# A gated convolution's complex sums and determinant moved from VectorE to TensorE, with logits scaled in place

## What was changed

Real and imaginary part of the own products are no longer formed by VectorE: TensorE multiplies the four products by the identity or its negative and accumulates them in PSUM (`complex_sum`). Trace minus determinant is formed in the same way, ahead of the other work of a turn, and its Ln on ScalarE moves from the start of a turn to the end of the one before. The forget gate times the power goes into SBUF. VectorE writes the scaled logits straight to where they stay, without ScalarE's copy that added the expert bias; the bias is added to the eight largest alone. The first two gates wait for ScalarE's exponential and only the third for VectorE's clamp.

```diff
+            def complex_sum(products, done):
+                for half, w, v, first in ((re, negated, 1, True), (re, ident, 0, False), (im, ident, 2, True), (im, ident, 3, False)):
+                    mm = nc.tensor.matmul(big[:, :, half], w[:, :], products[v], start=first, stop=not first)
+                mm.then_inc(s[done], 1)
+
             def gates(st, k):
                 m, g = st.slot(k), 2 * NG + st.group(k)
                 pe.wait_ge(s["xT"], g + 1)
-                if st.on(k - 1):
-                    pe.wait_ge(s["soft"], st.group(k))
                 for w in range(3):
+                    if st.on(k - 1):
+                        pe.wait_ge(s["soft" if w == 2 else "grown"], st.group(k))
...
             def conv1(st):
+                if st.on():
+                    if st.on(-1):
+                        pe.wait_ge(s["vector_did"], v_did(st, "ua", -1))
+                    pe.wait_ge(s["ahead_did"], ahead_did(st, "d"))
+                    nc.tensor.matmul(beta, ident[:, :], tr[st.slot()], start=True, stop=False)
+                    nc.tensor.matmul(beta, negated[:, :], de[st.slot()], start=False, stop=True).then_inc(s["det_ps"], 1)
...
                     nc.tensor.matmul(psV, centred[:, :], tT.rearrange("p g i -> p (g i)"), start=True, stop=True)\
                         .then_inc(s["centred_ps"], 1)
+                if st.on():
+                    pe.wait_ge(s["own_did"], own_did(st, "p4"))
+                    complex_sum(m_, "mu_ps")
+                if st.on(-1):
                     pe.wait_ge(s["tsqT"], g + 1)
...
                 if st.on():
-                    act.wait_ge(s["vector_did"], v_did(st, "V2"))
+                    act.wait_ge(s["vector_did"], v_did(st, "p4"))
                     square(quad, V2)
-                    act.wait_ge(s["vector_did"], v_did(st, "D"))
-                    nc.scalar.activation(inv, inv, ACT.Ln, bias=2.0, scale=-2.0).then_inc(s["lnd"], 1)
...
-                if st.on(-2):
-                    copy_logits(st, -2, 2)
...
                     square(quad, tr[m])
                     square(d2, de[m])
+                    act.wait_ge(s["det_ps"], st.group(1) + 1)
+                    nc.scalar.activation(inv, beta, ACT.Ln, bias=2.0, scale=-2.0).then_inc(s["lnd"], 1)
                     act.wait_ge(s["squared"], sq_did(st, "d2", 1))
                     square(d4, d2)
...
                     stt(V2, d_, -2.0, quad, ALU.mult, ALU.add)
-                    tt(inv, t_, d_, ALU.subtract)
                     after("V2")
+                    dve.wait_ge(s["lnd"], st.group() + 1)
                     tt(pw, t_, V2, ALU.mult)
...
-                    V.tensor_tensor(scaled, psV[:, 0:G * P // 2], rstd_e, ALU.mult).then_inc(s["scaled"], 1)
+                    to = logits[:, :].rearrange("p (i j) -> p j i", j=N)[:, bass.ds(G * g, G), :]
+                    V.tensor_tensor(to, psV[:, 0:G * P // 2].rearrange("p (g i) -> p g i", g=G),
+                                    rstd_e.rearrange("p (g i) -> p g i", g=G), ALU.mult).then_inc(s["logits"], 1)
...
+                    tt(pair(gf), pair(gl[m][:, 0]), both(beta), ALU.mult)
                     after("a0")
                     tt(pw, pw, a0, ALU.subtract)
                     after("a")
                     tt(pair(ua), pair(u), both(pw), ALU.mult)
-                    tt(pair(big), pair(gl[m][:, 0]), both(beta), ALU.mult)
...
-                    dve.wait_ge(s["own_did"], own_did(st, "p4"))
-                    tt(mu[:, :, re], m_[0], m_[1], ALU.subtract)
-                    tt(mu[:, :, im], m_[2], m_[3], ALU.add)
-                    after("mu_i")
-                    tt(big, big, mu, ALU.mult)
+                    after("gf")
+                    dve.wait_ge(s["mu_ps"], st.group() + 1)
+                    tt(big, gf, big, ALU.mult)
```

More of the change, by code:

```diff
@@ L113, in program @@
         ones = sb("ones", [P, P])
+        negated = sb("negated", [P, P])
         centred = sb("centred", [P, P])
@@ L188, in program @@
         bx = [carve(K, C) for _ in range(2)]
-        mu, ua = carve(K, C), carve(K, C)
+        gf, ua = carve(K, C), carve(K, C)
         m_, n_ = ([carve(K, CH) for _ in range(4)] for _ in range(2))
         tr, de = ([carve(K, CH) for _ in range(2)] for _ in range(2))
-        d2, d4, d8, V2, V4, V8, inv, y_, a0 = (carve(K, CH) for _ in range(9))
+        d2, d4, d8, V4, V8, inv, y_, a0 = (carve(K, CH) for _ in range(8))
+        V2 = bank[:, 6, K * C // 2:].rearrange("p (k c) -> p k c", k=K)
         big = psR.rearrange("p (k c) -> p k c", k=K)
@@ L195, in program @@
         pw, beta = (psCo[:, i * K * CH:(i + 1) * K * CH].rearrange("p (k c) -> p k c", k=K) for i in range(2))
-        rstd_e, scaled = carve(G * P // 2), carve(G * P // 2)
+        rstd_e = carve(G * P // 2)
         tsqT = tsq.rearrange("p k c -> p (k c)")
@@ L216, in program @@
         pack = carve(2 * TOP + 2)
-        top = pack[:, 0:TOP]
+        top = carve(TOP)
         nmax = carve(1)
@@ L268, in program @@
             "skip_ps", "skip", "comb_ps", "hid", "w2_ps", "xb", "rows_new", "tT_ps", "tT", "logits_ps", "logits",
-            "centred_ps", "tsqT", "ln_e", "rstd_e", "scaled", "gates_ps", "grown", "logged", "gates", "soft", "negated", "lnd", "inv", "bias", "vector_did", "ahead_did", "own_did", "squared",
+            "centred_ps", "tsqT", "ln_e", "rstd_e", "det_ps", "mu_ps", "gates_ps", "grown", "logged", "gates", "soft", "negated", "lnd", "inv", "bias", "vector_did", "ahead_did", "own_did", "squared",
             "ew_in", "cand", "ffn_v", "ffn_a", "ffn_t", "gathered", "scattered")}
@@ L296, in across @@
             return v.unsqueeze(2).broadcast_to([P, K, n])
-        V_OPS = ("m0", "u", "V2", "D", "p4", "V4", "p8", "V8", "p16", "x", "y", "nb", "b", "a0", "a", "ua", "gf",
-                 "mu_r", "mu_i", "hb", "h")
+        V_OPS = ("m0", "u", "V2", "p4", "V4", "p8", "V8", "p16", "x", "y", "nb", "b", "a0", "gf", "a", "ua",
+                 "hb", "h")
         AHEAD = ("m1", "m2", "m3", "m4", "bx_r", "bx_i", "s", "ff", "t", "d")
@@ L326, in program @@
         re, im = slice(0, CH), slice(CH, C)
-        V_FFN = ("top", "nmax", "top_at", "at", "v16", "i16", "sums", "best", "best_at", "pos", "pick", "picked", "row",
+        V_FFN = ("top", "biased", "nmax", "top_at", "at", "v16", "i16", "sums", "best", "best_at", "pos", "pick", "picked", "row",
                  "row_at0", "row_at1", "lane0", "lane1", "nbest", "scaled", "total", "inverse", "weight0", "weight1",
@@ L927, in conv1 @@
                     if st.on(-2):
-                        pe.wait_ge(s["scaled"], g)
+                        pe.wait_ge(s["logits"], NG + g)
                     nc.tensor.matmul(psV, centred[:, :], tT.rearrange("p g i -> p (g i)"), start=True, stop=True)\
                         .then_inc(s["centred_ps"], 1)
+                if st.on():
+                    pe.wait_ge(s["own_did"], own_did(st, "p4"))
+                    complex_sum(m_, "mu_ps")
+                if st.on(-1):
                     pe.wait_ge(s["tsqT"], g + 1)
@@ L986, in copy_tT, with copy_logits @@
                 nc.scalar.activation(tT.rearrange("p g i -> p (g i)"), psX, ACT.Identity).then_inc(s["tT"], 1)
-            def copy_logits(st, k, t):
-                g = (t - 1) * NG + st.group(k)
-                act.wait_ge(s["logits_ps" if t == 1 else "scaled"], g + 1 if t == 1 else st.group(k) + 1)
+            def copy_logits(st, k):
+                act.wait_ge(s["logits_ps"], st.group(k) + 1)
                 act.wait_ge(s["late_in"], 16 * LATE)
                 to = logits[:, :].rearrange("p (i j) -> p j i", j=N)[:, bass.ds(G * st.group(k), G), :]
-                nc.scalar.activation(to, (psS[1][:, 0:G * P // 2] if t == 1 else scaled).rearrange("p (g i) -> p g i", g=G), ACT.Identity,
-                                     bias=gbcol[:, t - 1:t]).then_inc(s["logits"], 1)
+                nc.scalar.activation(to, psS[1][:, 0:G * P // 2].rearrange("p (g i) -> p g i", g=G), ACT.Identity,
+                                     bias=gbcol[:, 0:1]).then_inc(s["logits"], 1)
             def copy_y(st, k, t):
@@ L1070, in tail @@
                 if st.on(-7):
-                    copy_logits(st, -7, 1)
+                    copy_logits(st, -7)
                 if st.on(-2):
@@ L1115, in _ @@
                 nc.scalar.activation(ident4[:, a, :], ident[:, :], ACT.Identity)
+            nc.scalar.activation(negated[:, :], ident[:, :], ACT.Identity, scale=-1.0)
             nc.scalar.activation(masked[:, :], ident[:, :], ACT.Identity, scale=MASKED).then_inc(s["masks"], 1)
@@ L1271, in conv1 @@
                     if st.on(-2):
-                        act.wait_ge(s["scaled"], g)
+                        act.wait_ge(s["logits"], NG + g)
                     nc.scalar.activation(rstd_e, psV[:, G * P // 2:], ACT.Ln, bias=EPS_T).then_inc(s["ln_e"], 1)
@@ L1475, in experts @@
                 after("top")
+                if f == 0:
+                    did(V.tensor_copy(pack[:, 0:TOP], top))
```

(11 more changed lines are left out.)

## The program it belongs to

```python
forget_gate = sigmoid(x_ri @ Wf + bf + 2.0)
input_gate = sigmoid(x_ri @ Wi + bi)
delta = softplus(x_ri @ Wd + bd) * 0.1
...
Bx_r = Br * x_r - Bi_ * x_i
Bx_i = Br * x_i + Bi_ * x_r
inp_r = delta[..., :c] * input_gate[..., :c] * Bx_r
inp_i = delta[..., c:] * input_gate[..., c:] * Bx_i
def step(h_state, _):
    h_r, h_i = h_state
    Ah_r = Ar * h_r - Ai * h_i
    Ah_i = Ar * h_i + Ai * h_r
    return ((fg_r * Ah_r + inp_r, fg_i * Ah_i + inp_i), None)
(h_r, h_i), _ = scan(step, h0, None, length=16)
...
logits = einsum('bsd,ed->bse', layernorm(t), gate_w) + gate_b
vals, idx = top_k(softmax(logits, axis=1).transpose(0, 2, 1), 8)
```

## Where the time went without the edit

| what | us |
|---|---|
| median of 3 runs | 1347.38 |
| lowest, highest | 1340.26, 1348.76 |
| the profiled execution | 1346.58 |
| its span | 1344.8 |
| busy in it: TensorE | 1068.4 |
| VectorE | 1018.1 |
| ScalarE | 918.8 |
| GpSimd | 738.0 |

### One profiled run, no edit

How to read it: one execution, slowest core, us unless ns; L and a number is a source line. 1 busy time by engine, 2 the same in 40 slices (tenths; PEclk the granted TensorE clock), 3 DMA queues, 4 the chain that set the end, 5 groups by cost and what they waited for, 6 DMA issues and landing times.

```text
span 1344.8 us, 24077 instructions
## 1 busy us (share of the span) xinstructions
PE 1068.4 (79%) x6309; PEld 805.4 (60%) x6309; DVE 1018.1 (76%) x1725; ACT 918.8 (68%) x1752; POOL 738.0 (55%) x833
## 2 busy tenths in 40 slices
PE   5999999997999989899977526686786778767534
PEld 4888888885777777777764324454454445445312
DVE  3766677653777677777646568999999999999983
ACT  3666666642788788887866956677767777776640
POOL 4333333322365555555442247878887887888701
PEclk9999999986999899998977855767667676676657
DMA  3222222222344334443329011222222222228400
GB/s 79 47 60 62 62 62 62 62 48 53 69 108 95 76 89 92 94 94 78 71 57 150 6 33 40 55 60 50 47 55 62 47 47 62 55 47 133 80 10 7
DMA packets 331060, 86.28 MB, mean 64 GB/s; under 512 B 325979, under 2 KB 330633, under 8 KB 331017
## 3 DMA queue, kind: packets, MB, share of 16 engines
q1 hardware_dynamic: 329784, 85.13, 29.4%
q0 software_dynamic: 512, 0.53, 0.2%
q10 hardware_dynamic: 720, 0.12, 0.0%
HBM read 60.30 MB, written 25.43 MB: 64 GB/s over the span
## 4 chain that ended last, share of the span: by engine, by line
PE 46%; ACT 18%; DVE 16%; issue 10%; POOL 6%; ACTq 1%; DMA 1%; DVEq 0%; POOLq 0%; SPq 0%
PE bank L743 9%; PE bank L722 8%; PE bank L910 7%; DVE bank L1581 4%; PE bank L689 3%; ACT L1097 3%; ACT L1096 3%; PE bank L732 3%; DVE zone L1584 3%; PE bank L708 3%; PE bank L653 3%; PE bank L699 2%; PE bank L719 2%; DVE bank L1584 2%; PE bank L905 2%
## 5 line engine op out<-in xcount | busy, mean ns | idle before, releaser
L522 POOL TENSOR_TENSOR zone<-zone 128x512 f32<-128x512 f32 x128 | 136.3, 1065 | 187.2 <-ACT zone L968 178.2
L515 POOL TENSOR_TENSOR zone<-zone 128x512 f32<-128x512 f32 x128 | 139.9, 1093 | 89.2 <-DVE zone L1372 73.8
L532 POOL TENSOR_TENSOR zone<-zone 128x512 f32<-128x512 f32 x64 | 81.2, 1269 | 188.2 <-DVE zone L1407 188.2
L910 PE MATMUL bank<-Wgblk,zone 128*128 128x128 f32 x768 | 179.3, 407 | 0.0
L910 PEld LDWEIGHTS bank<-Wgblk,zone 128*128 128x128 f32 x768 | 154.6, 299 | 37.3 <-issue 37.3
L722 PE MATMUL bank<-zone 64*128 64x128 f32 x1024 | 150.7, 288 | 0.0
L722 PEld LDWEIGHTS bank<-zone 64*128 64x128 f32 x1024 | 126.0, 191 | 37.9 <-issue 37.9
L743 PE MATMUL bank<-zone 128*128 128x64 f32 x1024 | 134.6, 290 | 10.3 <-ACT zone L1021 10.3
L743 PEld LDWEIGHTS bank<-zone 128*128 128x128 f32 x1024 | 132.1, 209 | 11.3 <-ACT zone L1021 11.3
L653 PE MATMUL bank<-ident,zone 128*128 128x128 f32 x384 | 67.1, 303 | 73.6 <-ACT zone L986 35.5
L1384 DVE TENSOR_REDUCE zone<-zone 128x8 f32<-128x512 f32 x128 | 86.9, 679 | 50.6 <-ACT zone L958 50.4
(11 more groups left out here) (215 smaller groups left out, 2620.2 us busy)
## 6 DMA issues: line engine op xcount, KB each, us to landing
zone<-in_x SPq DMA_DIRECT2D x192, 128.0 KB, 2.4
zone<-x_d SPq DMA_DIRECT2D x128, 128.0 KB, 2.4
head_d<-zone SPq DMA_DIRECT2D x64, 128.0 KB, 2.0
zone<-head_d SPq DMA_DIRECT2D x64, 128.0 KB, 2.5
x_d<-zone SPq DMA_DIRECT2D x64, 128.0 KB, 2.1
out<-zone SPq DMA_DIRECT2D x64, 128.0 KB, 2.1
zone<-in_L_ffn_weight SPq DMA_DIRECT2D x8, 512.0 KB
A<-in_L_ffn_weight SPq DMA_DIRECT2D x4, 512.0 KB
```

The costliest lines, as they stand in the source:

```text
L515: nc.gpsimd.tensor_tensor(flat(r.dst[m]), flat(r.src[m]), across(r.stats[m][:, 1, :]), ALU.subtract)\
L522: nc.gpsimd.tensor_tensor(flat(r.dst[m]), flat(r.dst[m]), across(r.stats[m][:, 4, :]), ALU.mult)\
L910: mm = nc.tensor.matmul(o[:, c], xT[m][:, c], Wgblk[:, w, :], start=False, stop=i == G - 1)
```

## Timing with the edit

The kernel now needs 0.56% more time.

| kernel | median us | runs | ratio to before, 95% interval |
|---|---|---|---|
| before | 1347.08 (1340.26 to 1355.08) | 10 | 1 |
| changed | 1355.01 (1351.60 to 1359.99) | 10 | 1.0056 (1.003 to 1.0081) |

The change costs 8 us, 0.6%.

The account below looks back on a forecast made before the run. GpSimd's closed loop through ScalarE was taken to bound a 14.76 us turn: +0.4 Ln, +0.6 to 1.5 matmuls and gates, -0.5 less disturbance, about +0.7, times 32, +22, giving 1369 us (8 in 10 between 1343 and 1400).

Parts of the forecast that it names:

- The cause named: Second convolution: ScalarE's Ln moves ahead of two squares and rstd onto GpSimd's loop, waiting for two new matmuls behind the gates.
- the term for the matmuls: Second convolution, GpSimd's loop: the Ln's wait for the new matmuls and the gates before them adds 0.6 to 1.5 us a turn.
- the ends of the stage: Before and after the second convolution's turns: no term of their own, the forecast being about +0.7 us times 32.
- GpSimd's loop: Second convolution: GpSimd works about 12.5 us a turn, then waits 2.2 us for ScalarE's rstd, a closed loop.
- The Ln's own 0.4 us: ScalarE in the second convolution: the Ln, moved ahead of two squares and rstd, adds 0.4 us a turn.
- The give-back of 0.5 us a turn: GpSimd in the second convolution: less disturbance by the removed VectorE operations gains perhaps 0.5 us a turn, products included.
- The way to the other side: Second convolution: TensorE nearly at full clock, gates early, GpSimd gains beyond the Ln; turn 14.3, 1333 us; over 1% faster 0.13.

## Afterwards

### Why the prediction was right in direction and nearly three times too large

**The outcome.** The changed kernel takes 1355.0 us against 1347.1, 8 us more. 1369 us had been forecast, +22, with a range of 1343 to 1400. The cause named was the right one; the term for the matmuls was put too high, and the ends of the stage at nothing.

**What binds a turn.** The prediction said that GpSimd's loop binds, not only busy VectorE: GpSimd finishes trace and determinant, ScalarE squares them, takes the variance's Ln and Exp, and GpSimd scales on. That held. VectorE's busy time fell from 47.35 to 39.12 of 50 us, and a turn still went from 14.76 to 15.14 us.

**The main cause, shown.** ScalarE's Ln of trace minus determinant was moved ahead of two squares and of rstd, and made to wait for two matmuls, which themselves wait for GpSimd's last product. GpSimd's wait grew from 2.28 to 3.16 us a turn. With this one instruction and its wait moved back behind rstd, all matmuls kept, the wait was 2.28 us again and the kernel took 1339.4 us, 15.6 less. With the difference on VectorE again it took 1330.9.

**The Ln's own 0.4 us.** Right: it took 0.38 us.

**The give-back of 0.5 us a turn.** Right in sum, as far as the rows go. GpSimd's groups sum to 366.2 us over 29.5 turns before (435 us / 14.76) and to 347.4 over 28.7 after (435 / 15.14), 12.4 and 12.1 a turn, and its wait ahead of the trace fell from 0.23 to 0.10: 0.47 together. VectorE's two sums and the difference, both inputs in SBUF, had taken 790 ns a time, and the same shape with an input in PSUM 432:

```profile
L1581 DVE TENSOR_TENSOR zone<-zone 128x256 f32<-128x256 f32 x85 | 65.0, 790 | 0.0
...
L1581 DVE TENSOR_TENSOR bank<-bank,zone 128x256 f32<-128x256 f32 x116 | 50.1, 432 | 4.0
```

They ran against GpSimd's centring (1131 ns, now 1043) and its trace (936 ns, now 782). The Trainium skill, GPSIMD Engine Reference, Specifications, says that GpSimd shares its SBUF interfaces with VectorE and contends with instructions of two SBUF inputs; by that rule, the trace agrees. The gain hangs on what meets what: the product before GpSimd's last one now takes 984 ns instead of 734, and 1142 with the Ln behind rstd, where GpSimd's groups are back at 12.4 us a turn.

**The step that failed: 0.6 to 1.5 us for the matmuls and the gates in front of them.** The forecast of about 0.7 us a turn holds 0.8 for this term (0.7 less the Ln's 0.4, plus the 0.5 given back). Measured in GpSimd's wait it is 0.50, the 0.88 that the wait grew less the Ln's 0.38, and so below the low end. ScalarE's own wait for TensorE ahead of the Ln is 0.65 us; it does not come on top of the Ln in full, as ScalarE starts an instruction before the last is over (in one turn the next square started at 1013.78 us and the Ln ended at 1013.88).

The forecast reckoned the new columns at the price of a row of the old trace, 4.8 us for 1536, on top of TensorE's 10.9 us a turn, 15.7 in all, and allowed only in part for a higher clock. TensorE was busy 11.1 us a turn (293.94 / 400 x 15.14), as the clock went from 0.70 to 0.92. The rows of the gates, before and after, then of the new matmuls:

```profile
L910 PE MATMUL bank<-Wgblk,zone 128*128 128x128 f32 x696 | 161.6, 405 | 0.0
...
L917 PE MATMUL bank<-Wgblk,zone 128*128 128x128 f32 x673 | 99.8, 292 | 0.0
L902 PE MATMUL bank<-zone,ident 128*128 128x256 f32 x168 | 50.3, 444 | 0.0
...
L902 PE MATMUL bank<-zone,negated 128*128 128x256 f32 x56 | 27.0, 576 | 23.2 <-POOL zone L588 23.0
...
L925 PE MATMUL bank<-zone,ident 128*128 128x256 f32 x56 | 19.5, 430 | 24.0 <-POOL zone L619 24.0
L926 PE MATMUL bank<-zone,negated 128*128 128x256 f32 x56 | 17.1, 388 | 0.0
```

The new ones cost 4.1 us a turn (113.9 over 28), not much under the 4.8. It is the old ones that got cheaper: the gates fell from 5.6 (161.6 over 29) to 3.6 us (99.8 over 28), and they are what stands in front of the Ln's two matmuls.

That the new work brings the clock is shown by runs. With the determinant alone on TensorE the clock was 0.66, the Ln waited 1.87 us, GpSimd 4.39, and the kernel took 1405.5 us. With the sums' four matmuls added to that as useless work it took 1371.8, at 0.92. With half of them left out of the full change the clock fell to 0.85 and the time rose to 1363.7.

Before the change, TensorE stood idle 42.7 us ahead of the logits and 35.1 ahead of the gates (in 435 us):

```profile
PE bank L936 <- ACT zone L1260: 42.7, 28, 2.0
...
PE bank L905 <- DVE zone L1643: 35.1, 25, 5.3
```

Now the sums stand in the first gap, and the gates follow at once. Its idle time is the same in sum (106 of 400 us in both), but it now goes from the sums through the logits into the gates without a long one. The Trainium skill, TensorE: Matmul & The Clock Gate, "What's actually happening", puts it so: "the default state is throttled, and activity releases the throttle". The runs agree: the kernels with all the sums in that gap ran more of the stage at the higher of the two clocks, 1.2 and 2.4 GHz (granted clock 0.86 to 0.93) than the ones without (0.66 and 0.70); with half of the sums it was 0.85.

**The sum again.** Wait +0.88, GpSimd -0.47: +0.4 us a turn, over 31 turns some 12 us, where the forecast had 0.7 and 22. (Its terms add up to 0.5 to 1.4, so that 0.7 lies under their middle; with the middle it would have missed by more.) The last addition moved 11.9 us away from the first (457.5 and then 469.4 us apart). The ends took 4 back, so that 8 remain; the forecast had put them at nothing. The first addition comes 1.8 us earlier (827.2, now 825.4), and the kernel ends 57.7 us after the last one, not 60.1. Neither is shown to be an effect of the change: two kernels that differ only in the place of the Ln start the stage's first input product at 799.2 and 805.6 us, and over the eight traces the last stretch takes 57.3 to 60.4 us.

**The way to the other side** that was named, a nearly full clock with the gates done before GpSimd's last product, happened in most turns (TensorE waited for that product in 22 of 28) and still did not make the kernel faster. Even such a turn waits 2.84 us, 0.6 more than before, as the Ln and the two matmuls remain, and GpSimd gives back 0.47.

**Still open.** With the Ln behind rstd the kernel took 1339.4 us, with the difference on VectorE 1330.9, at the same wait of GpSimd. No run takes these 8.5 us apart. In the two profiled executions, 11 us apart, most lies ahead of the stage: its first input product starts at 805.6 and at 797.5 us. The 31 turns hold 3.6 (14.54 and 14.42 us each), and GpSimd's product before the last takes 1142 and 984 ns in them. With one trace of each kernel it can't be said whether the 8.1 us ahead of the stage come with the kernel or with the execution.

### What to carry to other kernels

Find the closed loop that sets the turn, and leave new steps off it: work moved from a busy engine brings no gain when its new place stands ahead of what the other engine waits for. Here one Ln placed ahead of four short instructions, with its wait, cost 15.6 us. Price new matmuls by the clock that they will bring about, not by the one in the old trace: TensorE, granted 0.70 before, did a fifth more matmuls (1215 to 1478 in 400 us) in the same busy time at 0.92.

### What was not expected of the hardware

- Useless matmuls made a kernel 33.7 us faster (1405.51 to 1371.83), and fewer useful ones made one 8.7 us slower (1355.01 to 1363.73). The granted clock of the stage was 0.66, 0.92, 0.92 and 0.85.
- The same eight gate matmuls took 2.08 us in one place and 1.16 in another of the kernel before; in the changed kernel the rows of the turns shown have 1.16 throughout.
- VectorE's strided write of the logits, 128x256, took 593 ns, its dense one 413; it kept ScalarE's copy of 725 off the turn.
